# Tokens in one fp32 copy; scores, keys and skip as 64x64 pieces of the TensorE array

### What is the reference?

```python
x = jnp.concatenate([num_emb, cat_emb], axis=1)      # [2048, 39, 64], fp32
for l in range(3):
    Q = (x @ wq.T).reshape(b, f, H, D)               # K and V alike, H = 2, D = 32
    scores = jnp.einsum('bqhd,bkhd->bhqk', Q, K) / jnp.sqrt(jnp.float32(D))
    attn = softmax(scores, axis=-1)
    out = jnp.einsum('bhqk,bkhd->bqhd', attn, V).reshape(b, f, e)
    x = out @ wo.T + x @ wres.T
logits = x.reshape(b, -1) @ W_final.T + b_final
return sigmoid(logits.squeeze(-1))
```

### What does the change do?

Tokens are kept once per layer, in fp32, in two buffers that alternate by chunk; the high and low parts, `x_diag`, `x_end` and the split weights are gone. Every projection is now an fp32 matmul on the 64 rows of one sample half. Keys and skip are two 64x64 pieces, one per half, that write the two partition halves of one PSUM bank. Scores and worth are four pieces: sample half t reads its 64 rows and writes bank t, group g writes the partitions from 64g. Rows of the softmax tiles are now (g, query) in place of (t, query): 103 partitions in place of 78. Values write one bank per half. `ps_val` has two banks that the values of both layers and worth share (worth had a bank of its own), and one bank `ps_y` serves both layers (it was two); the skip product is issued directly ahead of the mixing.

```diff
-                def by_parts(out, w_parts, x_parts, stop=True):
-                    for k, (w, x) in enumerate(((0, 0), (0, 1), (1, 0))):
-                        last = nc.tensor.matmul(out, w_parts[w], x_parts[x], start=(k == 0), stop=(stop and k == 2), skip_group_check=True)
-                    return last
...
                 def project_keys(n, c):
-                    ng = groups_in(c)
                     for h in range(H):
-                        last = by_parts(ps_key[:, h * G * TOK:h * G * TOK + even(ng)], flat(key_parts, n, h), x_parts(n, ng))
+                        for t in range(T):
+                            half = slice(E * t, E * (t + 1))
+                            last = nc.tensor.matmul(ps_key[half, h * G * TOK:h * G * TOK + groups_in(c) * TOK],
+                                                    key_w[half, n, h, t, :], tokens_of(n, c)[half],
+                                                    start=True, stop=True, skip_group_check=True)
                     last.then_inc(key_done[n], 1)
                 def project_values(n, c):
                     for g in range(groups_in(c)):
-                        last = by_parts(ps_val[0:TOK, g * T * H * E:(g + 1) * T * H * E], (x_hi[n][:, g, :], x_lo[n][:, g, :]),
-                                        flat(val_parts, n))
+                        for t in range(T):
+                            half = slice(E * t, E * (t + 1))
+                            last = nc.tensor.matmul(ps_val[0:TOK, t, g * H * E:(g + 1) * H * E], x[n][half, c % 2, g, :],
+                                                    val_w[half, n, :, :].rearrange("p h e -> p (h e)"),
+                                                    start=True, stop=True, skip_group_check=True)
                     last.then_inc(val_done[n], 1)
                 def project_worth(c):
-                    ng = groups_in(c)
                     for h in range(H):
-                        last = by_parts(ps_worth[0:QROWS, h * G * TOK:h * G * TOK + even(ng)], flat(out_parts, h), x_parts(last_l, ng))
+                        for g in range(groups_in(c)):
+                            for t in range(T):
+                                half = slice(E * t, E * (t + 1))
+                                last = nc.tensor.matmul(ps_val[HALF * g:HALF * g + F, t, h * TOK:(h + 1) * TOK], out_w[half, h, :],
+                                                        x[last_l][half, c % 2, g, :], start=True, stop=True, skip_group_check=True)
                     last.then_inc(val_done[last_l], 1)
...
                 def score(n, c):
-                    for g in range(groups_in(c)):
-                        for j in range(J):
-                            k = (g * J + j) * H * F
-                            last = nc.tensor.matmul(ps_s[0:QROWS, k:k + H * F], x_diag[n][:, g, j, :, :].rearrange("p t q -> p (t q)"),
-                                                    keys[n][:, g, j, :, :].rearrange("p h k -> p (h k)"),
-                                                    start=True, stop=True, skip_group_check=True)
+                    for j in range(J):
+                        for g in range(groups_in(c)):
+                            for t in range(T):
+                                half = slice(E * t, E * (t + 1))
+                                last = nc.tensor.matmul(ps_s[HALF * g:HALF * g + F, t, j * H * F:(j + 1) * H * F],
+                                                        x[n][half, c % 2, g, j * F:(j + 1) * F],
+                                                        keys[n][half, g, j, :, :].rearrange("p h k -> p (h k)"),
+                                                        start=True, stop=True, skip_group_check=True)
                     last.then_inc(s_done[n], 1)
-                def skip_into(n, c):
-                    ng = groups_in(c)
-                    by_parts(ps_y[n][:, 0:even(ng)], flat(res_parts, n), x_parts(n, ng), stop=False)
-                def mix_values(n, c):
+                def skip_and_mix(n, c):
+                    for t in range(T):
+                        half = slice(E * t, E * (t + 1))
+                        nc.tensor.matmul(ps_y[half, 0:groups_in(c) * TOK], res_w[half, n, t, :], tokens_of(n, c)[half],
+                                         start=True, stop=False, skip_group_check=True)
                     for g in range(groups_in(c)):
                         for h in range(H):
                             for t in range(T):
-                                last = nc.tensor.matmul(ps_y[n][E * t:E * (t + 1), g * TOK:(g + 1) * TOK], vals[n][:, g, t, h, :],
-                                                        mix[n][:, g * H + h, :, t, :],
+                                last = nc.tensor.matmul(ps_y[E * t:E * (t + 1), g * TOK:(g + 1) * TOK], vals[n][:, t, g, h, :],
+                                                        mix[n][:, t * H + h, :, g, :],
                                                         start=False, stop=(h == H - 1), skip_group_check=True)
                     last.then_inc(y_done[n], 1)
...
-                def take_y_high(n, c):
-                    ng = groups_in(c)
+                def take_y(n, c):
                     act.wait_ge(y_done[n], c + 1)
-                    take_high(n + 1, ng, sums(n + 1, ng, slice(0, P)))
-                def take_y_halves(n, c):
-                    ng = groups_in(c)
-                    act.wait_ge(lo_ready[n + 1], c + 1)
-                    if n + 1 == last_l:
-                        if c:
-                            act.wait_ge(skip_ready, c)
-                        copy(x_end[:, 0:ng], sums(n + 1, ng, slice(0, P)))
-                    take_halves(n + 1, ng, [sums(n + 1, ng, rows) for rows in half_rows])
+                    if n + 1 == last_l and c >= 2:
+                        act.wait_ge(skip_ready, c - 1)
+                    copy(tokens_of(n + 1, c), ps_y[:, 0:groups_in(c) * TOK]).then_inc(x_ready[n + 1], 1)
```

More of the change, by code:

```diff
@@ L6 @@
 F32 = mybir.dt.float32
-F32R = mybir.dt.float32r
 I32 = mybir.dt.int32
@@ L29 @@
 TOK = J * F
-QROWS = T * F
+HALF = P // G
+QROWS = HALF + F
 GROUP = T * J
@@ L75, in recsys_attention @@
         mixed_w = sb("mixed_w", [E, H, T, E])
-        out_w = sb("out_w", [P, H, T, F])
+        out_w = sb("out_w", [P, H, F])
         skip_w = sb("skip_w", [P, F])
[L78 to L82, removed]
+        fin_b = sb("fin_b", [ZROWS, 1])
         ident = sb("ident", [P, P])
@@ L97, in recsys_attention @@
         tok_mul = sb("tok_mul", [G * NUM_ROWS, T, E])
[L100 to L103, removed]
+        x = [sb(f"x{n}", [P, 2, G, TOK]) for n in range(L)]
         keys = [sb(f"keys{n}", [P, G, J, H, F]) for n in range(L)]
-        vals = [sb(f"vals{n}", [TOK, G, T, H, E]) for n in range(L - 1)]
@@ L106, in recsys_attention @@
[L106 to L113, removed]
-        skip = sb("skip", [P, G, J, F])
-        num_h = sb("num_h", [QROWS, H, G, J])
@@ L116, in recsys_attention @@
[L116 to L124, removed]
+        vals = [sb(f"vals{n}", [TOK, T, G, H, E]) for n in range(L - 1)]
@@ new lines, in recsys_attention @@
+        probs = [sb(f"probs{n}", [QROWS, T, H, J, F]) for n in range(L)]
+        top = [sb(f"top{n}", [QROWS, T, J, H]) for n in range(L)]
+        den = [sb(f"den{n}", [QROWS, T, H, J]) for n in range(L)]
+        inv = [sb(f"inv{n}", [QROWS, T, H, J]) for n in range(L)]
+        mix = [sb(f"mix{n}", [TOK, T * H, J, G, F]) for n in range(L - 1)]
+        worth = sb("worth", [QROWS, T, H, J, F])
+        gain = sb("gain", [QROWS, T, H, J, F])
+        skip = sb("skip", [P, G, J, F])
+        num_h = sb("num_h", [QROWS, T, H, J])
@@ new lines, in recsys_attention @@
+        part_h = sb("part_h", [QROWS, T, H, J])
+        partial = sb("partial", [QROWS, T, CHUNKS, J])
+        partial_skip = sb("partial_skip", [P, G, CHUNKS, J])
+        z, size, ez, y = [sb(name, [ZROWS, G, T]) for name in ("z", "size", "ez", "y")]
+        ps_key, ps_t, ps_y, ps_x = bank("ps_key"), bank("ps_t"), bank("ps_y"), bank("ps_x")
+        ps_s = ctx.enter_context(nc.psum_tensor("ps_s", [P, T, 512], F32))
+        ps_val = ctx.enter_context(nc.psum_tensor("ps_val", [P, T, 512], F32))
@@ L204, in _ @@
                 sp.wait_ge(y_step, 6)
-                sp.dma_start(out, y[:]).then_inc(written, 16)
-                sp.wait_ge(written, 16)
+                for g in range(G):
+                    n = CHUNKS - (g >= groups_in(CHUNKS - 1))
+                    sp.dma_start(out[0:GROUPS * J].rearrange("(s j) t -> s j t", j=J)[g:g + G * (n - 1) + 1:G],
+                                 y[0:n * J, g, :]).then_inc(written, 16)
+                sp.wait_ge(written, 16 * G)
             @block.gpsimd
@@ L250, in multiply_worth @@
                         pool.wait_ge(num_done, c)
-                    ng = groups_in(c)
-                    nc.gpsimd.tensor_tensor(gain[:, :, 0:ng].rearrange("p h g j k -> p h g (j k)"),
```

(104 more changed lines are left out.)

172 lines of the change are left out of this document (62 added, 110 removed).

### What did one profiled run look like?

How to read it: one execution, slowest core, us unless ns; L and a number is a source line. 1 busy time by engine, 2 the same in 40 slices (tenths; PEclk the granted TensorE clock), 3 DMA queues, 4 the chain that set the end, 5 groups by cost and what they waited for, 6 DMA issues and landing times.

```text
span 278.8 us, 7152 instructions; the slowest of 8 cores (268.6 to 279.6 us)
## 1 busy us (share of the span) xinstructions
PE 251.7 (90%) x2655; PEld 233.0 (84%) x2655; DVE 220.5 (79%) x624; ACT 223.4 (80%) x556; POOL 154.7 (55%) x187
## 2 busy tenths in 40 slices
PE   4385999999999999999999999999999999999851
PEld 4374889998898898998988989989989999998641
DVE  6442658889888998898898988988989989889751
ACT  1325589989898998998988989989989989998730
POOL 6886447376484684764845748648558534202230
PEclk9997799999999999999999999999999999999965
DMA  3000000000000000000000000000000000000000
GB/s 72 12 14 14 10 10 9 9 12 8 6 8 9 12 9 8 11 9 6 12 8 11 7 8 9 11 9 7 12 11 6 8 6 2 4 0 4 0 0 0
DMA packets 3651, 2.66 MB, mean 10 GB/s; under 512 B 2230, under 2 KB 3490, under 8 KB 3618
## 3 DMA queue, kind: packets, MB, share of 16 engines
q0 software_dynamic: 2752, 1.73, 3.5%
q1 hardware_dynamic: 617, 0.28, 0.5%
q10 hardware_dynamic: 249, 0.20, 0.4%
HBM read 2.20 MB, written 0.00 MB: 8 GB/s over the span
## 4 chain that ended last, share of the span: by engine, by line
PE 83%; issue 5%; DVE 4%; ACT 3%; DMA 2%; POOL 1%; another core or an unknown queue 1%; POOLq 0%; DVEq 0%; ACTq 0%
PE ps_s L362 21%; PE ps_key L321 18%; PE ps_y L377 15%; PE ps_val L321 11%; PE ps_t L353 7%; PE ps_y L321 6%; PE ps_worth L321 4%; DMA tok_cat<-in_tables,row_sb 1%; PE ps_x L312 1%; POOL tok_cat L214 1%; ACT probs L603 1%; DMA cat_sb<-in_cat 1%; ACT keys L523 1%; DVE den L670 1%
## 5 line engine op out<-in xcount | busy, mean ns | idle before, releaser
L214 POOL DMA_INDIRECT tok_cat<-in_tables,row_sb x86 | 85.3, 992 | 29.7 <-issue 19.1
L252 POOL TENSOR_TENSOR gain<-probs,worth 78x468 f32<-78x468 f32 (+1 forms) x22 | 30.5, 1384 | 84.0 <-ACT worth L523 84.0
L362 PE MATMUL ps_s<-keys,x_diag 128*78 128x78 f32 x774 | 67.9, 238 | 5.1 <-issue 5.0
L362 PEld LDWEIGHTS ps_s<-keys,x_diag 128*78 128x78 f32 x774 | 62.3, 153 | 9.2 <-issue 8.9
L595 ACT ACTIVATE mix<-ps_t,same 117x312 f32<-117x312 f32 (+1 forms) x132 | 60.7, 521 | 3.9 <-PE ps_t L353 3.8
L688 DVE TENSOR_REDUCE top<-ps_s 78x6 f32<-78x234 f32 x129 | 45.4, 390 | 20.8 <-PE ps_s L362 19.1
L603 ACT ACTIVATE probs<-probs 78x468 f32<-78x468 f32 (+1 forms) x66 | 38.3, 584 | 20.9 <-DVE probs L695 14.5
L670 DVE TENSOR_REDUCE den<-probs 78x12 f32<-78x468 f32 (+1 forms) x66 | 40.9, 623 | 12.3 <-ACT probs L603 10.5
L377 PE MATMUL ps_y<-mix,vals 117*64 117x117 f32 x688 | 45.0, 272 | 0.7 <-ACT mix L595 0.5
L695 DVE TENSOR_TENSOR probs<-ps_s,top 78x234 f32<-78x234 f32 x129 | 45.0, 387 | 0.1
L321 PE MATMUL ps_key<-x_hi,key_hi 128*128 128x234 f32 (+1 forms) x132 | 42.6, 323 | 2.5 <-DVE x_lo L709 2.2
(11 more groups left out here) (105 smaller groups left out, 490.3 us busy)
## 6 DMA issues: line engine op xcount, KB each, us to landing
tok_cat<-in_tables,row_sb POOLq DMA_INDIRECT x86
key_in<-in_w_key ACTq DMA_DIRECT2D x1, 144.0 KB, 2.9
val_in<-in_w_val SPq DMA_DIRECT2D x1, 144.0 KB, 3.3
res_w<-in_wres_t SPq DMA_DIRECT2D x2, 32.0 KB
num_in<-in_num ACTq DMA_DIRECT2D x1, 52.4 KB
fin_in<-in_w_fin SPq DMA_DIRECT2D x1, 41.8 KB
cat_sb<-in_cat SPq DMA_DIRECT2D x1, 27.1 KB
fin_b<-in_b_fin ACTq DMA_DIRECT2D x1, 0.3 KB
```

The source lines that it names most:

```text
L214: pool.indirect_dma_start(out=tok_cat[:, c, n // T, n % T, :], out_offset=None, in_=tab_rows, in_offset=bass.IndirectOffsetOnAxis(ap=row_s ...
L362: last = nc.tensor.matmul(ps_s[0:QROWS, k:k + H * F], x_diag[n][:, g, j, :, :].rearrange("p t q -> p (t q)"), keys[n][:, g, j, :, :].rearr ...
```

### How long did it take before?

| what | value |
|---|---|
| time, median of 3 runs | 281.16 us (280.76 to 282.45) |
| profiled execution, span of the slowest core | 279.6 us |
| spans of the 8 cores | 268.6 to 279.6 us |
| TensorE matmul busy | 251.3 us, 90% |
| TensorE weight load busy | 231.5 us, 83% |
| ScalarE busy | 223.6 us, 80% |
| VectorE busy | 220.8 us, 79% |
| GpSimd busy | 154.9 us, 55% |
| chain that ended last | PE 80%, issue 5%, DVE 5%, ACT 4%, DMA 2% |

### Faster or slower?

Change in run time: +9.9%.

The changed kernel takes 309.5 us (median of 4 runs, 308.6 to 310.74) against 281.35 us (280.76 to 282.45): 1.099 times as long, 95% interval 1.094 to 1.105. It is slower, where 265 us had been forecast. In some executions one half of the chip shows a lower granted clock and takes longer; ratios are of the others, and where a run had no others, steps at the full clock are compared.

What follows compares the result with a forecast made beforehand. The prediction took TensorE's matmul time to bound the kernel: -0.6 us a step over 22 steps is -13 us, with the two ends -17 us, giving 265 us, 8 times in 10 between 248 and 292.

Steps and rivals of the forecast that it cites:

- TensorE sets the pace, so what counts is how long each group of matmuls holds it: Steady loop: TensorE, busy 39.24 of 40 us, bounds each step of about 11 us, over 22 steps.
- The terms of the sum: Each loop step: changes in TensorE time for scores, keys, values, skip and worth, together -0.6 us a step, -13 us over 22.
- The two ends: Start and end of the kernel: dropping second copies and the split, beside the chain in the loop, saves 4 us.
- four pieces overlap: Score and worth matmuls: four array pieces run 3.2 times as fast, so a score group takes 0.53 us, was 0.84.
- the way that the forecast named to the other side: Pieces do not overlap beyond two, or halves sharing a bank take turns: step +1 us, near 300 us; slower given 0.27.

### Why was the prediction wrong?

**The main cause.** On one half of the chip, TensorE's semaphore updates (the signals that a group of matmuls has ended) come late while GpSimd issues the gathers of the embedding rows, and in the changed kernel they are late by 9.2 us a step on the slowest core, in place of 2.4. In each step of that core ScalarE stands idle for 2.9 us before its copy of the keys of one layer, whose matmuls are told of 1.94 us after their end; the next scores wait for that copy, and the step is 12.35 us where it is 10.51 on cores without the lateness. The slowest core ends at 309 us where the cores of the other half end at 268. The proof is the changed kernel with its gathers issued early, eight a step, so that they stop half way: the affected cores fall from steps of 15 to 17 us (15.3 and 16.4 at the full clock) to 10.51 us in the first step without them, with the matmuls as they were. Beside those gathers the other half, without such late updates, took 10.5 to 12.7 us a step at the full clock.

**The step that failed: "TensorE sets the pace, so what counts is how long each group of matmuls holds it".** The forecast took a core's time to be the sum of TensorE's busy stretches. That held for the undisturbed half of the kernel before (10.68 us a step, TensorE busy for 40.00 of 40 us on core 4). It does not hold for the half that sets the metric. The trace of the kernel before already told so: cores 0 to 3 took 273 to 280 us against 269 on the others at the same clock, and most steps of the slowest took 11.3 us while gathers ran and 10.7 in the last one, without them. The forecast made nothing of that difference of 10 us. The chain of the slowest core was read as pure TensorE work because its waits were short then.

**The terms of the sum, on an undisturbed core,** each by its rows in the chain or the timeline of before and after, us a step: scores 2.52 to 1.65 (forecast -0.93, measured -0.87); keys 2.13 to 2.37 (forecast +0.66, measured +0.24); values 1.45 to 1.33 (forecast -0.46, measured -0.12); skip 0.86 to 1.15 (forecast +0.26, measured +0.29); worth 0.66 to 0.43 (forecast -0.13, measured -0.23). Left out of the forecast were the turned probabilities, 0.94 to 1.18, as their matmuls now have 103 rows in place of 78, and the turned tokens, 0.21 to 0.36, which now come right behind the mixing in place of a skip. Together TensorE lost 0.30 us of work a step, not 0.6. The chain of core 4, two rows of before and then one step of after (start, us, what):

```profile
146.78 0.53 PE ps_y L321 x3
147.31 0.14 PE ps_x L312 x2
```

```profile
141.70 0.70 PE ps_val L330 x8
142.40 0.54 PE ps_y L371 x4
142.94 0.95 PE ps_y L376 x16
143.89 0.29 PE ps_x L309 x2
...
144.25 0.55 PE ps_s L361 x24
144.79 0.79 PE ps_key L320 x8
145.59 0.58 PE ps_t L351 x4
146.17 0.63 PE ps_val L330 x8
...
150.78 0.92 ACT mix L560 x2
151.71 0.46 ACT worth L521
152.16 0.04 issue
152.21 0.70 PE ps_val L330 x8
```

**Of that 0.30 us only 0.17 arrived.** The chain now leaves TensorE at the end of a step: mixing copies, then the copy of worth, then the values, which wait for it because worth and values share one pair of banks. That TensorE no longer sets the pace even here is shown by the changed kernel with half of its score matmuls left out: each score group fell from 0.55 to 0.47 us, yet the undisturbed half stayed at 268.4 us, against 268.0, and its step went only from 10.51 to 10.49. So the steps could give 22 x 0.17 = 4 us, not 13. The two ends, put at 4 us to the good, cost time there: up to the fourth turning of the tokens some 1.5 us were won, but behind the last one the kernel took 39.4 to 40.5 us in place of 36.4 to 36.8, with 16 to 20 us at half the clock (1.2 GHz) in place of 11 to 14. In all the undisturbed half gained 1.2 us (269.2 to 268.0).

**The pieces work.** A score group of 24 records of 78 columns takes 0.55 us, where 24 at the former 70 ns each would take 1.68: four pieces overlap 3.1 times (3.2 had been assumed). The records show it: four of them start within 0.02 us, the next four about 0.07 us later. TensorE: Matmul & The Clock Gate of the Trainium skill, "Measured speedup vs the span model", lists 3.07 for four row tiles of 32 rows and 512 columns; these pieces are others, and the trace gives about the same. Eight key records of 234 columns take 0.79 us where 0.9 ns a column would be 1.68, an overlap of 2.1, although both sample halves write one bank: two records start 0.02 us apart, the next two 0.20 us after them. TensorEngine Tiling (Array Packing) of the Trainium skill says under "Restrictions and Gotchas" that different row tiles cannot access the same PSUM bank at once; here they write different partitions of it, and the trace shows no turn-taking. So the way that the forecast named to the other side, pieces that do not overlap and a time near 300 us, gave about the right time for a reason that does not occur: it priced a score group at 0.93 us. That the measured time lies near it is chance.

**What made the lateness worse.** In the changed kernel, the pair of gathers that waits for the turned tokens starts as 24 score records are issued within 0.55 us. With half of these score matmuls left out, updates on one core of the affected half are 3.2 us late a step and its step takes 11.54 us; with those same matmuls put back but cut to 2 columns, 10.2 us and 12.35 us at the same full clock (that half as a whole: 284 and 307 us, the latter at a lower clock). So the number of matmuls counts, not their columns. Yet neither their number in a step nor the place of the gathers explains it alone. The kernel before with 12 tiny matmuls more in each score group, none of which met the start of a gather, was 1.4 us late a step. The changed kernel with its gathers moved beside mixing and values was 4.4 us late on one core of that half and still took 304.0 us. What sets the amount, why only one half of the chip shows it, and what the updates are held by, stays open.

### What carries over to other kernels?

Look at the spans of all cores first, and where one half of the chip is longer at the same clock, compare the same step on a core of each half before any sum is made: the metric is the half with the extra waits. A wait whose releaser the profile cannot name, behind matmuls that it shows as ended, was a late update here: look at what GpSimd issues at that time. Cutting matmuls into small pieces bought TensorE time (a score group went from 0.84 to 0.55 us), but with indirect gathers beside them the same groups were told of up to 1.9 us late on half of the chip; where gathers run beside such pieces, take the gathers to another time and measure what is left.

### What did the runs show of the hardware?

- While GpSimd issues an indirect gather (0.96 to 0.99 us each), TensorE's semaphore updates can come up to 2 us late on the four cores of one half of the chip, with four gathers a step. On the other half, with the same program, none of the groups was over 0.05 us late in such a step, and on either half the updates of ScalarE and VectorE that the traces hold came within 0.01 us of their instruction's end.
- Held updates are let go together: three groups that ended at 148.66, 149.25 and 149.87 us were told of at 150.60, 150.66 and 150.75.
- The affected half was cores 0 to 3 in the first traces and cores 4 to 7 on the three chips of the experiments; in the traces of the two kernels the two halves had equal granted clocks (0.975 and 0.972 before, 0.971 and 0.971 after).
- Four 64x39 score records, two reading each half of the rows, started within 0.02 us of each other; two 64x64 key records that write the two partition halves of one PSUM bank started 0.02 us apart, each pair 0.20 us after the last.
- The same 128x78 weights used for two matmuls of 39 columns in place of one of 78 cost 2.5 us a step, or 0.84 us a score group: twice the records took twice the time, with no gain from the fewer columns.
